# The product that ends the query stage, done as three products of rounded parts, with the residual rows x held in DRAM meanwhile

## The diff under test

The last product of the query stage, `outputs`, becomes three products of rounded parts for each of its 8 chunks: high x high, high x low and low x high. ScalarE's copy of the turned features now rounds them to their high part, and VectorE gets a new pass per tile, `cross_low`, which subtracts the high part from PSUM; the outputs and the next transposes wait for it. `kv_out` is split likewise (`combined_low`, two passes per batch on VectorE, behind which the ring's slot is freed). The scaling of the key sums (`scale_sums`, two passes per batch) moves from VectorE to ScalarE. The low parts lie where x was in SBUF: x gets its offset from GpSimd in the key stage instead of the query stage, is stored to DRAM group by group, and loaded again in the networks stage. The addition of the rows stays as it was.

```diff
@@ -1430,6 +1430,7 @@
 HQ = 3
 SLAB = KD * HD * 4
 SUMS_AT, WV_AT = 77056, 212704
+X_AT, WIDE_AT = 16512, 158976
...
                 for j in range(G):
                     sp.dma_start(hk[:, 0, j, :], g.expert_sums[0][j * P:(j + 1) * P, :]).then_inc(tile_in[j], 16)
                 load(1)
+                for b in range(B):
+                    sp.dma_start(ln2_b[:, b, :], a["L1_attn_ln2_b"].partition_broadcast(P)).then_inc(ln2_in, 16)
...
                     sp.dma_start(f.h_dram[n * GT:(n + 1) * GT, :].rearrange("(t p) d -> p t d", p=P), hk[:, n % KV_RING]).then_inc(h_out[n % KV_RING], 16)
                     keep_turned(n)
+                    sp.wait_ge(x_shifted, n + 1)
+                    sp.dma_start(f.x_dram[n], g.x[:, n * G:(n + 1) * G, :].rearrange("p j d -> p (j d)")).then_inc(x_kept, 16)
...
+                def shift_x(n):
+                    if n:
+                        pool.wait_ge(h_ready, n)
+                    else:
+                        pool.wait_ge(tile_h, G)
+                        pool.wait_ge(ln2_gated, 1)
+                    x = g.x[:, n * G:(n + 1) * G, :]
+                    pool.tensor_tensor(x, x, ln2_b[:, n // 2:n // 2 + 1, :].to_broadcast([P, G, D]), ALU.add).then_inc(x_shifted, 1)
...
+                pool.wait_ge(ln2_in, 16 * B)
+                pool.tensor_tensor(ln2_b[:], ln2_b[:], mod[:, :, GA, :], ALU.mult).then_inc(ln2_gated, 1)
+                shift_x(0)
...
                         power(n + 2)
                     add_features(n)
+                    if n + 1 < NG:
+                        shift_x(n + 1)
@@ -1956,7 +1978,7 @@
...
         e, prod, squares = f.wide[:, 0, 0:3, :], f.wide[:, 0, 3, :], f.wide[:, 1, 3, :]
-        qnT = f.wide[:, 1, 0:2, :].rearrange("p i (c n) -> p i c n", c=CH)
+        qnT = nc.alloc_sbuf_tensor_at("qnT_hi", [P, 2, CH, P], F32R, offset=WIDE_AT + SLAB // 2 * G)
...
-        kv_out = lambda b: f.sums[:, b].rearrange("p k n -> p (k n)").rearrange("p (c d) -> p c d", c=CH)
-
-        kv_in, ln2_in, ln2_gated = mk.sem("kv_in"), mk.sem("ln2_in"), mk.sem("ln2_gated")
+
+        at = lambda name, shape, offset, dt: nc.alloc_sbuf_tensor_at(name, shape, dt, offset=X_AT + offset)
+        kv_out_hi = [nc.alloc_sbuf_tensor_at(f"kv_out_hi{b}", [P, CH, D], F32R, offset=SUMS_AT + b * SLAB) for b in range(B)]
+        kv_out = lambda b: kv_out_hi[b]
+        kv_out_lo = [at(f"kv_out_lo{i}", [P, CH, D], i * SLAB, F32R) for i in range(2)]
+        qnT_lo = at("qnT_lo", [P, 2, CH, P], 2 * SLAB, F32R)
...
-        freed = {"query": squared, "dash": shifted, "kv": kv_ready, "out": kv_out_ready}
+        freed = {"query": squared, "dash": shifted, "kv": kv_ready, "out": kv_low}
...
             def _(pool):
-                pool.wait_ge(ln2_in, 16 * 2 * B)
-                for i, s in enumerate((SA, CA)):
-                    pool.wait_ge(normed, i + 2)
-                    pool.tensor_tensor(mod[:, :, s, :], mod[:, :, GA, :], mod[:, :, s, :], ALU.mult).then_inc(ln2_gated, 1)
-                pool.wait_ge(ln2_gated, 1)
-                for n in range(NG):
-                    pool.wait_ge(normed, n + 4)
-                    x = g.x[:, n * G:(n + 1) * G, :]
-                    pool.tensor_tensor(x, x, mod[:, n // 2:n // 2 + 1, SA, :].to_broadcast([P, G, D]), ALU.add)
+                pool.wait_ge(ln2_in, 16 * B)
+                pool.tensor_tensor(mod[:, :, CA, :], mod[:, :, GA, :], mod[:, :, CA, :], ALU.mult)
@@ -2043,11 +2061,8 @@
             def _(dve):
                 v = Steps(dve, own)
 
-                def scale_sums(b):
-
-                    for k in range(KD):
-                        part = f.sums[:, b, k, :]
-                        dve.tensor_scalar(part, part, alpha[:, b:b + 1], eps_sum[:, b, k:k + 1], ALU.mult, ALU.add).then_inc(scaled, 1)
+                def scale_totals(b):
+
                     v.mark(dve.tensor_scalar(f.ksum(b), f.ksum(b), alpha[:, b:b + 1], KERN_EPS * N, ALU.mult, ALU.add))
...
+                def cross_low(i):
+                    dve.wait_ge(crossed_out, i + 1)
+                    if i >= 2:
+                        dve.wait_ge(out_done, i - 1)
+                    dve.tensor_tensor(qnT_lo[:, i % 2], turn_ps[:], qnT[:, i % 2].bitcast(F32), ALU.subtract).then_inc(crossed_low, 1)
+
+                def combined_low(b):
+                    for half in range(2):
+                        chunks = slice(half * CH // 2, (half + 1) * CH // 2)
+                        dve.wait_ge(kv_out_ready, 2 * b + half + 1)
+                        dve.tensor_tensor(kv_out_lo[b % 2][:, chunks, :], slot(use["out", 2 * b + half]).rearrange("p (c d) -> p c d", c=CH // 2),
+                                          kv_out(b)[:, chunks, :].bitcast(F32), ALU.subtract).then_inc(kv_low, 1)
...
+                dve.sem_inc(eps_ready, 1)
                 dve.wait_ge(alpha_done, 1)
-                scale_sums(0)
+                scale_totals(0)
                 for s in range(-Q_AHEAD, NT + 2):
                     i = s + Q_AHEAD
                     if 0 <= s + 1 < NT:
                         normalise(s + 1)
+                    for b in range(B):
+                        if kv_step(b) == s - 1:
+                            combined_low(b)
                     if i < NT:
                         diag(i)
                     if 0 <= s - 2 < NT:
                         finish(s - 2)
+                    if 0 <= s < NT:
+                        cross_low(s)
                     if i < NT:
                         shift(i)
                     if s >= 0 and s % TB == TB - 4 and s // TB + 1 < B:
-                        scale_sums(s // TB + 1)
+                        scale_totals(s // TB + 1)
                     if s == ROWS_AT_STEP:
                         net_stats(0)
...
+                def scale_sums(b):
+                    for k in range(KD):
+                        part = f.sums[:, b, k, :]
+                        act.activation(part, part, ACT.Identity, scale=alpha[:, b:b + 1], bias=eps_sum[:, b, k:k + 1]).then_inc(scaled, 1)
...
                 act.wait_ge(alpha_in, 1)
                 act.activation(alpha[:], alpha[:], ACT.Exp).then_inc(alpha_done, 1)
+                act.wait_ge(alpha_done, 1)
+                act.wait_ge(eps_ready, 1)
+                scale_sums(0)
                 for s in range(-Q_AHEAD, NT):
                     i = s + Q_AHEAD
                     if i < NT:
                         square(i)
-                    if s >= 0:
+                    if 0 <= s < NT:
                         cross(s)
+                    if s >= 0 and s % TB == TB - 4 and s // TB + 1 < B:
+                        scale_sums(s // TB + 1)
                     for b in range(B):
                         if kv_step(b) == s:
@@ -2225,18 +2270,21 @@
                 def cross(i):
                     pe.wait_ge(normed, i + 1)
                     if i:
-                        pe.wait_ge(crossed_out, i)
+                        pe.wait_ge(crossed_low, i)
                     for c in range(CH):
                         last = pe.transpose(turn_ps[:, c, :], e[:, i % 3, c * P:(c + 1) * P], g.ident[:])
                     last.then_inc(crossed, 1)
 
                 def outputs(i):
-                    pe.wait_ge(crossed_out, i + 1)
-                    pe.wait_ge(kv_out_ready, 2 * (i // TB) + 2)
+                    pe.wait_ge(crossed_low, i + 1)
+                    pe.wait_ge(kv_low, 2 * (i // TB) + 2)
                     if i >= 2:
                         pe.wait_ge(finished, i - 1)
+                    into, high, low = out_ps[:, i % 2, 0:D], kv_out(i // TB), kv_out_lo[i // TB % 2]
                     for c in range(CH):
-                        last = pe.matmul(out_ps[:, i % 2, 0:D], qnT[:, i % 2, c, :], kv_out(i // TB)[:, c, :], start=(c == 0), stop=(c == CH - 1))
+                        pe.matmul(into, qnT[:, i % 2, c, :], high[:, c, :], start=(c == 0), stop=False)
+                        pe.matmul(into, qnT[:, i % 2, c, :], low[:, c, :], start=False, stop=False)
+                        last = pe.matmul(into, qnT_lo[:, i % 2, c, :], high[:, c, :], start=False, stop=(c == CH - 1))
                     last.then_inc(out_done, 1)
...
+        f.x_dram = nc.dram_tensor("x1_dram", (NG, P, G * D), F32, kind="Internal").ap()
...
                 sp.dma_start(raw[:], a["L1_ffn_W1"].rearrange("(k p) n -> p k n", p=P)).then_inc(raw_in, 16)
                 load(2)
                 load(3)
+                for n in range(NG):
+                    sp.dma_start(g.x[:, n * G:(n + 1) * G, :].rearrange("p j d -> p (j d)"), f.x_dram[n]).then_inc(x_in[n], 16)
                 sp.wait_ge(low2_done, 1)
                 sp.dma_start(raw2[:], a["L1_ffn_W2"].rearrange("(c p) n -> p c n", p=P)).then_inc(raw2_in, 16)
...
                 def finish(n):
                     dve.wait_ge(out_rstd, n + 1)
+                    dve.wait_ge(x_in[n], 16)
```

(18 more changed lines are left out.)

## What the kernel has to compute

```python
def _softmax_kernel_feats(data, proj, is_query):
    data_dash = jnp.einsum('bnhd,md->bnhm', data * dn, proj)
    diag = jnp.sum(jnp.square(data), axis=-1, keepdims=True) * (dn * dn) / 2.0
    mx = jnp.max(data_dash, axis=-1, keepdims=True) if is_query else jnp.max(data_dash)
    return ratio * (jnp.exp(data_dash - diag - mx) + EPS_KERN)

q, k, v = (einsum('bnd,dhk->bnhk', x, W) for W in (Wq, Wk, Wv))
qf = _softmax_kernel_feats(q, proj, True)
kf = _softmax_kernel_feats(k, proj, False)
kv = jnp.einsum('bnhm,bnhd->bhmd', kf, v)
num = jnp.einsum('bnhm,bhmd->bnhd', qf, kv)
den = jnp.einsum('bnhm,bhm->bnh', qf, jnp.sum(kf, axis=1))
attn_out = jnp.einsum('bnhd,hdo->bno', num / den[..., None], Wo)
out1 = _layernorm(x + attn_out, ln1_g, ln1_b)
h = jax.nn.elu(out1 @ W1 + b1)
return _layernorm(out1 + h @ W2 + b2, ln2_g, ln2_b)
```

## Where the time went without the edit

| | us |
|---|---|
| median of 3 runs | 1596.75 (1593.96 to 1601.59) |
| the profiled execution, its time | 1591.25 |
| the profiled execution, its span | 1589.3 |
| PE busy in the span | 1464.6 (92%) |
| DVE busy | 1145.7 (72%) |
| ACT busy | 688.2 (43%) |
| POOL busy | 542.4 (34%) |
| the query stage's output products, first to last start | 874.6 to 1186.6 |
| from 1000 to 1060 us: PE, DVE, ACT, POOL busy | 60.00, 43.41, 19.32, 0.00 |

### Its profile

One profiled execution on the slowest core, in us unless ns is written; L12 is line 12 of the kernel. 1 busy time (PEld: TensorE's weight loads), 2 busy tenths in 40 slices (PEclk: granted clock), 3 DMA queues, 4 the chain that ended last, 5 costly groups with the idle time before them and its releaser, 6 DMA issues. The chain is left out here.

```text
span 1589.3 us, 23492 instructions
## 1 busy us (share of the span) xinstructions
PE 1464.6 (92%) x8615; PEld 1206.2 (76%) x8615; DVE 1145.7 (72%) x2279; ACT 688.2 (43%) x1288; POOL 542.4 (34%) x529
## 2 busy tenths in 40 slices
PE   8878569999994799999998999999998999989997
PEld 6445458999993666666646888888887989979996
DVE  6577795774104788788747878787876888999995
ACT  1135125555553222222223233333347777767774
POOL 2412035555652222222310220000005555547666
PEclk7888679999997999999999999999999999999999
DMA  6537829999973211111114011111212000000001
GB/s 212 221 129 243 279 64 268 273 292 276 288 197 95 106 67 66 67 66 67 67 53 160 27 54 54 53 54 54 67 38 102 15 27 14 1 1 27 28 14 40
DMA packets 125617, 167.86 MB, mean 106 GB/s; under 512 B 13840, under 2 KB 89656, under 8 KB 124480
## 3 DMA queue, kind: packets, MB, share of 16 engines
q1 hardware_dynamic: 111712, 144.89, 27.0%
q0 software_dynamic: 9216, 12.59, 4.4%
q10 hardware_dynamic: 4576, 8.90, 1.6%
HBM read 124.36 MB, written 41.99 MB: 105 GB/s over the span
## 5 line engine op out<-in xcount | busy, mean ns | idle before, releaser
L2540 POOL TENSOR_TENSOR ff_hid_lo<-ff_hid,ff_hid_hi 128x512 fp32r<-128x512 f32 x128 | 174.0, 1363 | 158.8 <-ACT ff_hid_hi L2455 157.5
L1327 PE MATMUL h_ps<-xT,w 128*128 128x128 f32 x1536 | 203.6, 287 | 1.1 <-ACT xT L967 1.1
L1327 PEld LDWEIGHTS h_ps<-xT,w 128*128 128x128 f32 x1536 | 190.6, 199 | 9.6 <-issue 9.6
L2792 PE MATMUL ff_down<-ff_w_hi,ff_hid_hi 128*128 128x256 f32 x512 | 146.6, 286 | 7.0 <-POOL ff_hid_lo L2540 4.5
L2793 PE MATMUL ff_down<-ff_w_lo,ff_hid_hi 128*128 128x256 f32 x512 | 145.1, 283 | 0.0
L2794 PE MATMUL ff_down<-ff_w_hi,ff_hid_lo 128*128 128x256 f32 x512 | 145.1, 283 | 0.0
L1440 PE MATMUL k_ring<-w_hi,hT_hi 128*128 128x512 f32 x256 | 118.8, 464 | 9.8 <-DVE hT_lo L1666 3.7
L1882 PE MATMUL k_acc<-wide_rows,hk 128*128 128x512 f32 x256 | 119.4, 599 | 2.5 <-ACT wide_rows L1816 2.5
L1158 DVE TENSOR_TENSOR yT<-yT_ps,b2T 128x256 f32<-128x256 f32 x48 | 20.4, 425 | 132.4 <-PE yT_ps L1341 130.9
L2239 PE MATMUL q_out_ps<-kv_sums,wide_rows 128*128 128x256 f32 x512 | 115.5, 379 | 0.0
L1807 ACT ACTIVATE k_squares<-k_ring 128x1024 f32<-128x1024 f32 x32 | 32.8, 1025 | 180.8 <-PE k_ring L1442 180.8
(11 more groups left out here) (463 smaller groups left out, 3482.8 us busy)
## 6 DMA issues: line engine op xcount, KB each, us to landing
w<-in_L_ffn_W_dram SPq DMA_DIRECT2D x48, 1024.0 KB, 6.0
w<-in_L_ffn_W_dram SPq DMA_DIRECT2D x48, 256.0 KB, 8.2
expert_sum_dram<-f_zero SPq DMA_DIRECT2D x8, 1024.0 KB, 15.1
x<-in_L_attn_x_dram SPq DMA_DIRECT2D x4, 1024.0 KB, 11.1
h_dram<-hg SPq DMA_DIRECT2D x8, 512.0 KB, 4.0
h_dram<-hk SPq DMA_DIRECT2D x8, 512.0 KB, 6.0
hT_dram<-hT_hi SPq DMA_DIRECT2D x8, 512.0 KB, 6.6
hT_dram<-hT_lo SPq DMA_DIRECT2D x8, 512.0 KB, 7.4
```

The costliest lines, as they stand in the source:

```text
L1327: last = pe.matmul(h_ps[:, e % 2, s * KD + c, :], w1[:, ring_slot(e % RING), s, k, c::KD], xT[:, e % 2, k, :], start=(k == 0), stop=(k == ...
L2540: pool.tensor_tensor(hid_lo[:, m % PARTS, :], hid[:, m % WHOLES, :], hid_hi[:, m % PARTS, :].bitcast(F32), ALU.subtract).then_inc(part_low, 1)
L2792: pe.matmul(into, hid_hi[:, m % PARTS, tile], high[:, c, :], start=(c == 0 and j % 2 == 0), stop=False)
```

## On the chip

Run time went up by 1.8%.

The changed kernel takes 1626.39 us (median of 4 runs, 1624.13 to 1628.79) against 1596.38 us: a ratio of 1.0185, 95% interval 1.016 to 1.021, slower by 30 us. The forecast of 1614 us had the direction and missed the size; its range ended at 1624.

What follows compares the result with a forecast made beforehand. VectorE was to set the query stage's pace at 10.46 us a tile. Terms of +16, +3, -4, +1, +1.5 and 0 to +1 made about +18 us, giving 1614 us, between 1605 and 1624.

Steps and rivals of the forecast that it cites:

- 24 plain steps: Query stage: ordinary tile steps, each 0.66 us longer because VectorE sets the pace; +16 us in all.
- three fuller ones near the end: Query stage: three late steps already full on VectorE with the network's first work; +1.1 us each, +3.
- GpSimd's shifts have room in the key stage: Key stage: GpSimd can take the additions of x's offset; with x's storing and loading, 0 to +1 us.
- the new low parts free the ring later, but TensorE arrives with slack: Query steps making kv_out: later freeing of the ring was expected to meet slack on TensorE; -1.3 us each, -4.
- TensorE's gain: Query stage outputs: 24 rounded products take 2.83 us instead of 3.26, so TensorE needs 9.37 us a tile.
- ScalarE's scaling ahead of the queries: Before the query stage's first squares: ScalarE's scaling was expected to cost +1 us.
- the last tiles' chain: End of the query stage: the last tiles' chain with VectorE's extra pass was expected to cost +1.5 us.

## Looking back

### Why the forecast was right in direction and short by 12 us

- **Main cause: the pass that VectorE does per tile for the low part of the features stood in its closed loop** (the chain of passes and waits that brings VectorE from one tile to the same place in the next). Shown. The forecast said that VectorE's loop was only 0.49 us shorter than TensorE's 9.80 us a tile, that a pass of 1.15 us net would use this up, and that VectorE would then set the pace. The period went to 10.34 us, and 15.6 of the 37 us between the two profiled spans came from this. With the pass moved behind the subtraction, where VectorE had idled 1.12 us for ScalarE's exponential, the period was 9.21 us and the kernel stood 7.3 us above the kernel before (1602.03 us) instead of 30.0 (1626.39), with the same work. This step held.
- **The size of that term: 3 us too large.** The forecast had 0.66 us for each of 24 plain steps and 3 us for three fuller ones near the end, +19. Measured were 15.6 us over these 27 steps. The loop was taken as 9.31 us, the period less the wait, and the new period as 10.46. VectorE's loop when it waits for nothing but the exponential is 9.21 us (the period of three steps behind the first making of `kv_out` before the change, and again in the kernel without the pass), and with 1.13 us for the pass it makes 10.34. The steps were not alike either: most grew by 0.54 us, the three ahead of a later making of `kv_out` by 0.05, and four behind the first one by 1.1.
- **The first step that failed: "GpSimd's shifts have room in the key stage", 0 to +1 us.** It cost 10.6 us between the first and the last key tile. GpSimd had idle time there (17 us busy of 60), but what mattered was what VectorE did in the same 2.4 us: four small passes from SBUF to SBUF, on the way to the rows that TensorE turns next. They took 6.25 us instead of 3.53 and ended 0.5 us after GpSimd. With the additions left out the kernel stood 20.7 us above the kernel before instead of 30.0; with all of them done behind each group's peak, away from those four passes, 20.9 us, and the passes took 3.53 us again. x's part alone on the kernel before took 1604.91 us against 1594.71. The stores of x to DRAM cost nothing that shows in the key stage, as forecast: with the stores kept and the additions left out, it took its 289.5 us again. The Trainium skill, SBUF — State Buffer, section "Who interferes with whom", says that VectorE and GpSimd share one pair of SBUF ports under an exclusive lock: the loser "fully blocks", and it names `tensor_scalar` among the operations that can take the pair. The trace agrees: passes of 0.40 us at the least took up to 2.54 us, about one addition of GpSimd (2.45). One of the four was held so before the change, and two after it.
- **The second step that failed, and as large: "the new low parts free the ring later, but TensorE arrives with slack", -1.3 us for each of three steps in which `kv_out` is made and nothing for the first.** That was -4 us, and +6.8 were measured. The three later steps came out at +1.7, -0.5 and -0.5 us; the first one grew from 12.96 to 19.16. TensorE had no slack there: the ring's slot is now freed by VectorE's low part, behind a normalisation, and TensorE waited 2.7 us for it. About 3 us come with the change in any case: in the three kernels with the least of it this step took 16.2 us.
- **The other 3 us of that first step** came in three kernels (the changed one, the one without x's additions and the one without VectorE's new pass), where it took 18.6 to 19.2 us. Two things lengthened it, and their sizes add up. GpSimd's multiplication of a gate fell on VectorE's first pass of the normalisation and stretched it from 1.23 us to between 2.5 and 3.25, so that the low parts were done 0.8 to 1.5 us later behind the subtraction (9.9 to 10.7 us, against 9.13). And TensorE's granted clock was at its lower level (0.50 of full speed, 1.2 GHz) for some 3 us at its restart or just behind it: the 12 products behind the wait took 4.26 to 4.44 us, against 2.86 in the kernels with 16.2 us, where the clock was 1.00 at that point. Why the clock was low there in these three and not in the others stays open: TensorE had waited 2.7 to 3.8 us before it, but in two of the others it had waited 3.0 us. With x's part alone the same pass was stretched to 2.81 us and the step stayed at 12.96, so the stretched pass costs only where TensorE waits for what stands behind it.

The pass of the normalisation that was hit, with its wait, and then TensorE's granted clock in the changed kernel (windows: from:to, length, busy time and instructions of PE, PEld, DVE, ACT, POOL, then PEclk, DMA share, GB/s):

```profile
869.77 3.08 DVE L2086 SCALAR_TENSOR_TENSOR wide_rows<-wide_rows,key_totals 128x1024 f32<-128x1024 f32 x1 [1.12 <-ACT wide_rows L2182]
```

```profile
864.00:868.00 4.00, 2.41 (x22) 2.21 (x20) 3.93 (x5) 1.18 (x2) 0.00 (x0) 1.00 0.73 180
868.00:872.00 4.00, 3.21 (x11) 2.69 (x12) 2.88 (x2) 1.78 (x2) 2.35 (x1) 0.77 0.42 144
872.00:876.00 4.00, 2.17 (x7) 1.42 (x5) 3.90 (x5) 1.33 (x2) 0.00 (x0) 0.81 0.00 0
876.00:880.00 4.00, 3.16 (x8) 2.49 (x9) 1.92 (x2) 0.00 (x0) 0.00 (x0) 0.62 0.00 0
880.00:884.00 4.00, 4.00 (x22) 3.34 (x21) 1.46 (x2) 1.94 (x2) 0.00 (x0) 0.95 0.01 4
```

TensorE's restart behind the wait, in the changed kernel (starts 0.43 us apart) and then in the one with GpSimd's additions moved (0.23 us apart):

```profile
876.84 0.72 PE L1441 MATMUL q_ring<-w_hi,hT_hi 128*128 128x512 f32 x1 [2.67 <-DVE kv_out_lo L2110]
877.35 0.63 PE L1442 MATMUL q_ring<-w_lo,hT_hi 128*128 128x512 f32 x1
877.78 0.63 PE L1443 MATMUL q_ring<-w_hi,hT_lo 128*128 128x512 f32 x1
```

```profile
865.79 0.50 PE L1441 MATMUL q_ring<-w_hi,hT_hi 128*128 128x512 f32 x1 [3.00 <-DVE kv_out_lo L2115]
866.13 0.39 PE L1442 MATMUL q_ring<-w_lo,hT_hi 128*128 128x512 f32 x1
866.36 0.40 PE L1443 MATMUL q_ring<-w_hi,hT_lo 128*128 128x512 f32 x1
```

- **TensorE's gain was real and larger than forecast.** The forecast had 9.80 - 0.43 = 9.37 us a tile. With VectorE's new pass moved into its wait, TensorE's tiles stood 9.18 us apart without a wait, and VectorE set the pace at 9.21. The products of the outputs gave 0.4 us, and 0.2 more came from the product behind them: after a full float32 product the first rounded one had held the next back by 0.42 us, after a rounded one by 0.23. The kernel with both the new pass and GpSimd's additions moved took 1592.81 us (ratio 0.9991, 0.997 to 1.0012): the gain of some 0.6 us a tile is what pays for the rest of the losses.
- **What stays open:** the last 4.2 us of the spans, behind the last query tile (0.5 of them before the last rows are added, the rest in the networks), and the 0.9 us ahead of the keys, were not tested; times of the same kernel scatter by about as much. The forecast's small terms, +1 for ScalarE's scaling ahead of the queries and +1.5 for the last tiles' chain, stand against -1.1 us between the last key tile and the first query tile and +0.5 behind the last query tile.

### What to carry to other kernels

Before a pass is added to an engine that nearly sets the pace, write down its closed loop with the waits inside it: a pass behind the wait for another engine's answer can be free, the same pass elsewhere costs in full (some 23 us here, for one line moved). When work moves to an idle GpSimd, look at what VectorE does in the same microseconds and not at GpSimd's idle share: 8 additions of 2.4 us cost 9 to 11 us beside VectorE's four SBUF passes, and nothing that shows in a place where they did not meet the rows' normalisation. Where TensorE is made to wait at a hand-over, read its granted clock for the stretch just behind the wait: 12 products there took 4.4 us in one kernel and 2.9 in another, which means over 4 us didn't show. A product of rounded parts that replaces a full float32 one is worth its own time plus what the full one did to its successor.

### What the runs showed of the hardware

- VectorE's `tensor_scalar` on 256 float32 elements, SBUF to SBUF, took 0.40 us at the least and up to 2.54 us while GpSimd added 1024 elements (2.4 us each), before the change too; its pass from PSUM and its maximum in the same stretch kept 1.22 us. When VectorE's pass with two SBUF inputs was first, it kept its 1.23 us and GpSimd's addition took 3.04 us instead of 2.45.
- Rounded products of 256 columns stood 0.118 us apart and those of 512 columns 0.23, at a granted clock of 1.00. Three of the former for a chunk (0.353 us) are faster than one full float32 product of 256 columns (3.26 us for 8, 0.408 each).
- The first rounded product after a full float32 one started its successor 0.42 us later instead of 0.23, a switch of about 0.2 us.
- TensorE's products of 512 columns stood 0.43 us apart at a granted clock of 0.50 and 0.23 at 1.00. Behind a wait of 2.7 us, 12 of them took 4.44 us (mean granted clock 0.62); behind one of 3.0 us in another kernel they took 2.86 us (1.00).
